# A four-stage graph network on one core: layer 5's output moved to stage A's bank, layer 4's front in streams of its own, and the periods arranged anew

**Profile.** The page is one execution under the profiler, slowest core; times in us unless marked ns, Lnnn a source line. Parts: engine busy times, 40 slices in busy tenths (PEclk is TensorE's granted clock), DMA queues, the critical chain, the costliest instruction groups (busy, mean ns, idle before and its releaser), DMA issues.

```text
span 2982.6 us, 86753 instructions
## 1 busy us (share of the span) xinstructions
PE 2845.0 (95%) x33864; PEld 2130.4 (71%) x33864; DVE 2593.1 (87%) x7450; ACT 2096.4 (70%) x6036; POOL 846.5 (28%) x1227
## 2 busy tenths in 40 slices
PE   7999999999999999999999999999999999999998
PEld 5777777777777777777777777777777776777778
DVE  5898898898898898898898898898898898988984
ACT  5677777777767767767767767767767767777763
POOL 1222322232322232322222222222222222222221
PEclk8999999999999999999999999999999999999999
DMA  6122222221222222221222222222222222222222
GB/s 205 37 50 46 50 50 44 50 53 41 50 55 41 49 57 41 47 58 41 47 58 41 48 55 44 48 54 45 47 52 47 48 50 48 49 47 49 47 45 44
DMA packets 458215, 154.80 MB, mean 52 GB/s; under 512 B 415312, under 2 KB 457808, under 8 KB 457808
## 3 DMA queue, kind: packets, MB, share of 16 engines
q1 hardware_dynamic: 457808, 149.25, 24.1%
HBM read 35.92 MB, written 12.58 MB: 16 GB/s over the span
## 4 chain that ended last, share of the span: by engine, by line
DVE 58%; PE 25%; ACT 6%; issue 6%; POOL 3%; DMA 2%; SPq 0%; DVEq 0%; ACTq 0%; POOLq 0%
PE bank_c L373 13%; DVE neg_head_max L1041 9%; DVE score L1036 8%; DVE prob_halves L1049 4%; DVE m_lo L850 4%; DVE head_min L1057 3%; DVE den_eps L904 3%; PE bank_c L560 2%; DVE delta_b L960 2%; DVE stats_a L856 2%; PE bank_b L373 2%; PE bank_a L373 2%; PE bank_b L405 2%; ACT node_b L643 1%; DMA pt_halves<-prob_halves 1%
## 5 line engine op out<-in xcount | busy, mean ns | idle before, releaser
L1190 POOL TENSOR_TENSOR prob_halves<-prob,prob_halves 128x384 f16<-128x384 f32 x512 | 469.1, 922 | 959.1 <-DVE prob_halves L1049 959.1
L767 ACT ACTIVATE prob<-score,neg_head_max 128x128 f32<-128x128 f32 x1536 | 501.8, 392 | 72.6 <-DVE neg_head_max L1041 68.3
L373 PE MATMUL bank_c<-htc_hi,w_lo 128*128 128x128 f16 x2304 | 405.5, 219 | 0.0
L373 PE MATMUL bank_c<-htc_lo,w_hi 128*128 128x128 f16 x2304 | 405.5, 219 | 0.0
L373 PE MATMUL bank_c<-htc_hi,w_hi 128*128 128x128 f16 x2304 | 405.4, 219 | 0.0
L373 PE MATMUL bank_a<-w_hi,hta_hi 128*128 128x384 f16 x1152 | 376.9, 328 | 7.4 <-ACT bank_a L638 4.2
L373 PE MATMUL bank_a<-w_lo,hta_hi 128*128 128x384 f16 x1152 | 376.5, 328 | 0.0
L1036 DVE SCALAR_TENSOR_TENSOR score<-bank_c,bias 128x384 f32<-128x384 f32 x512 | 282.0, 551 | 80.1 <-PE bank_c L560 79.6
L638 ACT ACTIVATE bank_a<-bias_rows 128x384 f32<-128x384 f32 x384 | 191.5, 499 | 186.8 <-DVE hta_lo L853 184.7
L1041 DVE TENSOR_REDUCE neg_head_max<-score 128x3 f32<-128x384 f32 x512 | 281.4, 550 | 9.0
L373 PE MATMUL bank_a<-w_hi,hta_lo 128*128 128x384 f16 x1152 | 251.3, 327 | 0.0
(11 more groups left out here) (196 smaller groups left out, 8935.5 us busy)
## 6 DMA issues: line engine op xcount, KB each, us to landing
x_in<-x SPq DMA_DIRECT2D x64, 192.0 KB, 2.4
out<-y_out SPq DMA_DIRECT2D x64, 192.0 KB, 2.2
pt_halves<-prob_halves SPq DMA_TRANSPOSE x512, 2.8
w_stage<-w_t SPq DMA_DIRECT2D x11, 576.0 KB, 5.3
adj_in<-adj SPq DMA_DIRECT2D x64, 64.0 KB, 2.1
adj_t<-adj_turned SPq DMA_DIRECT2D x64, 64.0 KB, 2.1
score<-w_t SPq DMA_DIRECT2D x4, 576.0 KB, 7.6
prob<-w_t SPq DMA_DIRECT2D x4, 576.0 KB, 7.2
```

Source lines behind the costliest of these rows:

```text
L373: mm = nc.tensor.matmul(out_ap, a, b, start=first and i == 0, stop=last and i == len(pairs_of) - 1, skip_group_check=True)
L767: ex = nc.scalar.activation(prob[:, j, c, :], score[:, j, c, :], ACT.Exp, bias=neg_head_max[:, j, c:c + 1])
L1190: P.tensor_tensor(prob_halves[:, j, 1, :, :], prob[:, j, :, :], prob_halves[:, j, 0, :, :], ALU.subtract)\
```

**Starting point.**

- time, median of 3 runs: 2987.67 us (2986.79 to 2989.04)
- profiled execution, its own time: 2984.41 us
- its span: 2982.6 us
- TensorE (PE) busy: 2845.0 us (95%), granted clock 0.996
- weight loads (PEld) busy: 2130.4 us (71%)
- VectorE (DVE) busy: 2593.1 us (87%)
- ScalarE (ACT) busy: 2096.4 us (70%)
- GpSimd (POOL) busy: 846.5 us (28%)
- layer 5's `head_out` on VectorE: nine times from 918.3 to 1278.4 us: one graph every 45.0 us

**Computes.**

```python
h = maximum(_layernorm(x), 0); x = x + _L0_gnn_ref(h, adj, ...)  # layers 0, 1: softmax(h h^T) * adj, three weights
h = maximum(_layernorm(x), 0); x = x + _L1_gnn_ref(h, adj, ...)  # layers 2, 3: left/right scores, exp, adj, layer norm
h = maximum(_layernorm(x), 0); x = x + _L2_gnn_ref(h, adj, adj, ...)  # layer 4
h = maximum(_layernorm(x), 0); x = x + _L3_gnn_ref(h, adj, ...)  # layer 5

def _L2_gnn_ref(x, spatial_encoding, edge_encoding, Wq, Wk, Wv, bv, Wo, bo):   # 12 heads of 32
    q = (x @ Wq.T).reshape(b, n, 12, 32)
    k = (x @ Wk.T).reshape(b, n, 12, 32)
    v = (x @ Wv.T + bv).reshape(b, n, 12, 32)
    bias = (spatial_encoding + edge_encoding)[:, None]
    scores = einsum('bqhd,bkhd->bhqk', q, k) * scale + bias
    row_nonzero = any(scores != 0, axis=-1, keepdims=True)
    scores = where(row_nonzero, scores, -inf)
    p = nan_to_num(softmax(scores, axis=-1))
    out = einsum('bhqk,bkhd->bqhd', p, v).reshape(b, n, h)
    return out @ Wo.T + bo

def _L3_gnn_ref(input_graph, adj, Wq, bq, Wk, bk, Wv, bv, beta):               # 12 heads of 32
    q, k, v = (split_heads(input_graph @ W + b) for W, b in ((Wq, bq), (Wk, bk), (Wv, bv)))
    scores = einsum('bhqd,bhkd->bhqk', q, k) / sqrt(32) + beta * adj_e
    scores = where(adj_e > 0, scores, -9e15)
    probs = softmax(scores, axis=-1)
    return einsum('bhqk,bhkd->bhqd', probs, v)         # heads put side by side again
```

**Modification.**

- Layer 5's output products go to bank a0 of stage A (`out_banks = (c0, a0)`), layer 4's stay in c0. TensorE may write them into a0 only once stage A of the graph three further (`OUT_LAG`) has had its attention turned and read there, and stage A of the graph after that may turn its nodes into a0 only once the output has been read.
- The values (`v_hi`, `v_lo`) have a tile for each of the two layers.
- Layer 4's front (evictions, low parts, scores) leaves the stream of stage C: on TensorE the scores join the stream `t`, on ScalarE and VectorE there is a new stream `k`. Layer 4's scores no longer wait for the output of layer 5 of the graph before. In return its exponentials, its halves and its transposes wait until layer 5 of the graph before has done with the same quad of `prob`, `prob_halves` and `pt_halves`.
- The output products signal each quad and not only the last one.
- `y_out` is one tile and not two, and the tile `zeros` is gone: the bank is cleared with the identity times 0.
- The strings of all five engines, the starts of the streams, the places of the weight splits at the start, and the places and numbers of filling matmuls that keep TensorE busy at the beginning and the end are new.

```diff
+OUT_LAG = 3
...
 ORDER = {
-    "pe": "wwcbyyyyyyyyaxxcxxxxxabxtxyyyybyaycbcayccywwcwwbwwxxxaxxxxacabxxcccawcwyybwwb",
-    "act": "aeenbgwnenmicwqwbjjjccccjbcgbcfcccbxbaecccaeewecbwcwcbcbngafeiiipbx",
-    "dve": "xpbpippaapbbabbbcjbnjjcancccbcchbccchhaahabcababbaxbqabbabbpcbapacccachcbchcchazhbabaazaaa"
-           "zaipbbapbib",
-    "pool": "haammqcbnbhhhahbhhh",
-    "sp": "ultttttttts",
+    "pe": "cwyybwwbwwcbyayyyyyyyxxcxxxxxabxtxyyyybyaybyaywwtbwwwwxxaxxccxxcxcacbaxcxccaw",
+    "act": "gwenwmicnwbjccjccjnbcbfjcgkbxccbakeknakeewebcwcwccqbbfagexipbaeieib",
+    "dve": "bbpbipppaipbabbbabcjbcacccjbccbjhaccnabhaqbkacbabaxnbhhakbbabbbaacaccbcchcchaczhhzbbpaazaa"
+           "apaaipbabxp",
+    "pool": "bmbhmnqahhbhhhhhaac",
+    "sp": "lsttttttttu",
 }
 FIRST = {
-    "pe": {"a": (0, 6), "b": (2, 0), "c": (3, 6), "t": (3, 0), "w": (0, 8), "x": (2, 0), "y": (3, 8)},
...
+    "pe": {"a": (0, 6), "b": (2, 2), "c": (3, 7), "t": (3, 0), "w": (0, 11), "x": (2, 0), "y": (3, 10)},
...
-        v_hi = sb("v_hi", [128, HEADS, HEAD + 1], f16)
-        v_lo = sb("v_lo", [128, HEADS, HEAD], f16)
+        v_hi = ring("v_hi", 2, [128, HEADS, HEAD + 1], f16)
+        v_lo = ring("v_lo", 2, [128, HEADS, HEAD], f16)
...
+        out_banks = (c0, a0)
...
@@ turn_probabilities, on the DMA queue
                     for j in range(QUADS):
                         sp.wait_ge(*prob_lo_ready.at(g, quad(4 + l, j)))
+                        if l == 0 and g:
+                            sp.wait_ge(*pv_done.at(g - 1, quad(5, j)))
@@ TensorE, chain_a
+                    if l == 0 and g > OUT_LAG:
+                        pe.wait_ge(*head_out_ready.at(g - OUT_LAG - 1, 2))
                     turned(a0, lambda c: node_a[:, c * 128:(c + 1) * 128]).then_inc(ta_done[g], 1)
@@ TensorE, start_c
+            def scores(g, k):
+                pe.wait_ge(*q_ready.at(g, k))
+                pe.wait_ge(*k_ready.at(g, k))
+                pe.wait_ge(*v_lo_ready.at(g, k))
+                for c in range(CHUNKS):
+                    for j in range(QUADS):
+                        rows = slice(j * HEAD, (j + 1) * HEAD)
+                        mm = nc.tensor.matmul(c_banks[j][:, c * 128:(c + 1) * 128], qk[rows, c, 0, :],
+                                              qk[rows, c, 1, :], start=c == 0, stop=True, skip_group_check=True)
...
                 turned(c3, lambda c: node_c[0][:, c * 128:(c + 1) * 128]).then_inc(tc_done[g], 1)
                 yield
+                scores(g, 1)
+                yield
@@ TensorE, chain_c
-                    if l == 0 and g:
-                        pe.wait_ge(*head_out_ready.at(g - 1, 2))
...
+                    if l:
+                        scores(g, k)
+                        yield
                     for j in range(QUADS):
+                        if l and j == 0:
+                            pe.wait_ge(*attn_ta_ready.at(min(g + OUT_LAG, graphs - 1), 2))
                         pe.wait_ge(*pt_landed[j].at(g, k))
                         for c in range(CHUNKS):
                             h = QUADS * c + j
-                            whole = c0[:, h * (HEAD + 1):(h + 1) * (HEAD + 1)]
-                            nc.tensor.matmul(whole, pt_halves[:, j, 0, c, :], v_hi[:, h, :], start=True, stop=False)
...
+                            whole = out_banks[l][:, h * (HEAD + 1):(h + 1) * (HEAD + 1)]
+                            nc.tensor.matmul(whole, pt_halves[:, j, 0, c, :], v_hi[l][:, h, :], start=True, stop=False)
...
@@ ScalarE, chain_c
+                        if l == 0 and g:
+                            act.wait_ge(*prob_lo_ready.at(g - 1, quad(5, j)))
@@ VectorE, probabilities_high
+                        if l == 0 and g:
+                            dve.wait_ge(*pt_landed[j].at(g - 1, 2))
```

More of the change, by code:

```diff
@@ L21 @@
 ORDER = {
-    "pe": "wwcbyyyyyyyyaxxcxxxxxabxtxyyyybyaycbcayccywwcwwbwwxxxaxxxxacabxxcccawcwyybwwb",
-    "act": "aeenbgwnenmicwqwbjjjccccjbcgbcfcccbxbaecccaeewecbwcwcbcbngafeiiipbx",
-    "dve": "xpbpippaapbbabbbcjbnjjcancccbcchbccchhaahabcababbaxbqabbabbpcbapacccachcbchcchazhbabaazaaa"
-           "zaipbbapbib",
-    "pool": "haammqcbnbhhhahbhhh",
-    "sp": "ultttttttts",
+    "pe": "cwyybwwbwwcbyayyyyyyyxxcxxxxxabxtxyyyybyaybyaywwtbwwwwxxaxxccxxcxcacbaxcxccaw",
[4 more added lines that the diff above has]
+    "sp": "lsttttttttu",
 }
 FIRST = {
[5 rows of a table removed]
[5 rows of a table added]
 }
 SPLITS = {
[L38 to L45, removed]
+    "act": [(0, -1), (0, -1), (0, -1), (0, -1), (0, -1), (0, -1), (0, -1), (0, 24),
+            (0, 27), (0, 45), (0, 46), (0, 48), (0, 59), (1, 8), (1, 16), (1, 18),
+            (1, 27), (1, 45), (2, 22)],
+    "dve": [(0, -1), (0, -1), (0, -1), (0, -1), (0, -1), (0, -1), (0, 4), (0, 72),
+            (0, 78), (0, 78), (0, 100), (1, 13), (1, 21), (1, 26), (1, 68), (1, 68),
+            (1, 68), (2, 16), (2, 65)],
+    "sp": [(0, -1), (0, -1), (0, -1), (0, 9), (0, 10), (1, 5), (1, 5), (1, 7),
+            (1, 7), (2, 10), (3, 5)],
 }
@@ L49 @@
 WARM_FIRST = {
[3 rows of a table removed]
+    (0, 69): 49, (1, 1): 8, (1, 9): 13, (1, 13): 11, (1, 29): 38, (1, 40): 11, (1, 53): 12, (1, 56): 11,
+    (1, 69): 22, (2, 11): 6, (2, 33): 16, (2, 38): 6, (2, 40): 6, (2, 47): 8, (3, 1): 8, (3, 13): 7,
 }
 WARM_LAST = {
[5 rows of a table removed]
[4 rows of a table added]
 }
@@ L98, in gnn_stack_kernel @@
         x2 = ring("x2_", 2, [128, D])
-        y_out = ring("y_out", 2, [128, D])
+        y_out = sb("y_out", [128, D])
         node_a = sb("node_a", [128, D])
@@ L105, in gnn_stack_kernel @@
         attn_ta = sb("attn_ta", [128, 2, 128])
-        zeros = sb("zeros", [128, 128])
         sides = sb("sides", [128, 2, D])
@@ L184, in gnn_stack_kernel @@
         x_loaded, adj_loaded = Signal("x_loaded", 1, 16, 2), Signal("adj_loaded", 1, 16, 4)
-        y_stored = Signal("y_stored", 1, 16, 2)
+        y_stored = Signal("y_stored", 1, 16)
         node_a_ready, ta_done = Signal("node_a_ready", 2), Signal("ta_done", 2)
@@ L225, in gnn_stack_kernel @@
         head_min_ready, zero_test_ready = Signal("head_min_ready", 2), Signal("zero_test_ready")
-        pv_done, r_head_ready, r_used_ready = Signal("pv_done", 2), Signal("r_head_ready", 2), Signal("r_used_ready")
+        pv_done, r_head_ready, r_used_ready = Signal("pv_done", 8), Signal("r_head_ready", 2), Signal("r_used_ready")
         head_out_ready = Signal("head_out_ready", 2)
@@ L290, in store @@
                 sp.wait_ge(*y_ready.at(g))
-                sp.dma_start(out[g:g + 1, :, :].rearrange("a p d -> (a p) d"), y_out[g % 2][:, :]).then_inc(y_stored[g], 16)
+                sp.dma_start(out[g:g + 1, :, :].rearrange("a p d -> (a p) d"), y_out[:, :]).then_inc(y_stored[g], 16)
             def load_weight(m):
@@ L365, in _ @@
             woven("sp", later_weights(), l=stream(loads), u=stream(loads_turned), t=stream(turn_probabilities), s=stream(stores))
-            for g in range(max(graphs - 2, 0), graphs):
-                sp.wait_ge(*y_stored.at(g))
+            sp.wait_ge(*y_stored.at(graphs - 1))
         @block.tensor
@@ L536, in weight_b @@
                     yield
+            def scores(g, k):
[7 more added lines that the diff above has]
+                                              qk[rows, c, 1, :], start=c == 0, stop=True, skip_group_check=True)
+                        if c == CHUNKS - 1:
+                            mm.then_inc(score_done[g], 1)
             def start_c(g):
@@ L551, in chain_c @@
                         yield
-                    pe.wait_ge(*q_ready.at(g, k))
-                    pe.wait_ge(*k_ready.at(g, k))
-                    pe.wait_ge(*v_lo_ready.at(g, k))
-                    if l == 0 and g:
-                        pe.wait_ge(*head_out_ready.at(g - 1, 2))
[L557 to L564, removed]
+                    if l:
+                        scores(g, k)
+                        yield
                     for j in range(QUADS):
+                        if l and j == 0:
+                            pe.wait_ge(*attn_ta_ready.at(min(g + OUT_LAG, graphs - 1), 2))
                         pe.wait_ge(*pt_landed[j].at(g, k))
@@ L568, in chain_c @@
                             h = QUADS * c + j
-                            whole = c0[:, h * (HEAD + 1):(h + 1) * (HEAD + 1)]
-                            nc.tensor.matmul(whole, pt_halves[:, j, 0, c, :], v_hi[:, h, :], start=True, stop=False)
[L571 to L575, removed]
+                            whole = out_banks[l][:, h * (HEAD + 1):(h + 1) * (HEAD + 1)]
+                            nc.tensor.matmul(whole, pt_halves[:, j, 0, c, :], v_hi[l][:, h, :], start=True, stop=False)
+                            nc.tensor.matmul(whole, pt_halves[:, j, 1, c, :], v_hi[l][:, h, :], start=False, stop=False)
+                            mm = nc.tensor.matmul(whole[:, 0:HEAD], pt_halves[:, j, 0, c, :],
+                                                  v_lo[l][:, h, :], start=False, stop=True)
```

(83 more changed lines are left out.)

**Predicted.** TensorE was taken to set the pace, busy 43.26 of 45.00 us per graph, with VectorE close behind. 2987.7 us, less 32 us won back, plus 5 us for the deeper pipeline, gave 2961 us, range 2922 to 3000 us.

**Outcome.** Faster: a run takes 2.9% less time than it did.

The changed kernel takes 2899.88 us (median of 4 runs, 2896.83 to 2902.9), the kernel before beside it 2987.23 us (median of 4, 2983.91 to 2989.04). The ratio is 0.9709 with a 95% interval of 0.9692 to 0.9726: 87.4 us less. I had forecast 2961 us and a range down to 2922 us.

The account below looks back on a forecast made before the run.

Parts of the forecast that it names:

- TensorE waits for VectorE in one part of the period, and spreading VectorE's load wins that back: TensorE's waits for htc_lo and attn_b, about 0.72 and 0.58 us per graph, shrink once VectorE's uneven load is spread.
- At most 1.74 us per graph can be won, and I estimate a third, 0.5 us, 32 us in all: Graph time 45.00 us less TensorE's busy 43.26 us leaves 1.74 us; a third won back, 32 us over 64 graphs.
- With layer 5's output in stage A's bank, layer 4's front can run earlier, and that opens the gain: Layer 4's front and scores run before layer 5's output is read, so VectorE's load can be spread; 0.5 us per graph.
- A deeper pipeline costs 5 us: Layer 5's output comes later in its period, priced at 5 us at the end.
- The transposes' gate and the bank's handover could cost 1.0 us per graph and turn the result: Waits on pt_halves and bank a0 stall TensorE 1.0 us per graph, giving 3025 us; chance of slower 0.25.

**Why the prediction was right in its direction and wrong in its size.**

**What the outcome came from.** The change gained 87 us mainly because the new orders take VectorE's instructions out of the way of GpSimd's subtraction of the probability halves. Before, a product of 128x1 that reads two tensors in SBUF (den_eps, in each of layers 0 and 1) started inside that subtraction twice per graph and ended only with it: 742 ns in place of 151. With that one product computed two steps earlier, and nothing else of the change, the kernel before took 2920.4 us, 65 us less. With the order untouched and the product written so that it reads one tensor and a scalar per partition, it took 2923.3 us, 63 us less, so it is the hold-up that costs and not the place. With the subtraction left out, the kernel before took 2865.7 us, 120 us less, and the changed kernel 2900.3 us, the same as with it. VectorE's instructions, their lengths summed, shrank by 131 us in the first case and by 12 us in the second. So the old order lost up to 120 us behind GpSimd (what the transposes gain from starting earlier is in this number and was not separated), and the new one loses little, none of which the time shows. Some of that little may be hidden by the wait for the transposes, which grew from 4.7 to 6.5 us in eight graphs.

**What the change gave back.** Layer 4's transposes wait for layer 5's products of the graph before, on the same tile; this gate is new. With a second tile the changed kernel took 2861.9 us, 38 us less. The two ends agree to 4 us: 2865.7 us for the old arrangement without the hold-ups, 2861.9 us for the new one without the gate. The gain of 87 us is thus about 120 us of hold-ups removed, less 38 us for the gate, and some 4 us for the rest. That the two effects add up so simply is arithmetic over separate runs and was not shown in one run.

**"TensorE waits for VectorE in one part of the period, and spreading VectorE's load wins that back":** right in the engine and in the place, wrong in the means. TensorE's waits for two of VectorE's results (htc_lo, the low half of stage C's turned activations, and attn_b, the attention of layers 2 and 3), 0.72 and 0.58 us per graph, are gone. But they also went in the old order with the subtraction left out, where no load had been spread.

**"At most 1.74 us per graph can be won, and I estimate a third, 0.5 us, 32 us in all":** this is the step that failed. The term measured 1.58 us per graph, 100 us over 63 graphs, three times the estimate. The third rested on no row. The ceiling was not one either: it took TensorE's busy time of 43.26 us per graph as the least possible, and with the second tile a graph takes 42.64 us. I had treated VectorE's 40.17 us per graph as work that could only be moved. It held about 2.2 us per graph that was no work (in den_eps, in delta_b, a product of 128x128 in layers 2 and 3, and in the casts of the probabilities): in the trace a held instruction shows as busy, and not as idle. Of the 7.39 us in which VectorE was busy from 1000 to 1008 us, the stretch on which I had built the argument, 1.04 us were such hold-ups (a cast of 0.67 us in place of 0.35, a delta_b of 1.00 us in place of 0.28). The rows to see it in were there, a 128x1 product of 0.63 us among others of 0.15 us.

**"With layer 5's output in stage A's bank, layer 4's front can run earlier, and that opens the gain":** not what brought the gain. With the output put back into bank c0 and the new orders kept, layer 4's front still early, the changed kernel took 2908.5 us, so the bank is worth 9 us. The tiles alone, put into the kernel before, gave 3.6 us. And the old order, with layer 4's front late, reached 2865.7 us once nothing was held up behind the subtraction. What the earlier front is worth by itself was not measured. I took the named parts of the change for its cause and passed over the reordered strings.

**"A deeper pipeline costs 5 us":** right in sign, too small. The first output came 14.5 us later.

**"The transposes' gate and the bank's handover could cost 1.0 us per graph and turn the result":** the gate is real, 0.6 us per graph by the kernel with the second tile; for the handover of the bank no wait of TensorE shows in eight graphs. I had named the right cost, but set it against a gain that was three times too small. That the result stayed faster, as forecast, is so in part luck: the gain forecast for the bank and the spreading of the load was not what came.

The Trainium skill, page "SBUF — State Buffer", section "SBUF: two separate sides", states that VectorE and GpSimd share one port pair as an exclusive lock. It says that a VectorE instruction in a mode that uses two ports, or with two inputs in SBUF against a GpSimd instruction that reads SBUF, needs that lock, and that whichever of the two starts first has it for the whole instruction. The traces agree: den_eps started at 1018.24 us and ended at 1018.87 us, the subtraction at 1018.86 us. The casts, with one tensor in SBUF, fit the rule only if they run in such a two-port mode. No run here shows the mode itself; they take 0.35 us where VectorE's other instructions of 128x384 take about 0.55. By that rule the loss could have been estimated from the timeline beforehand: 2.2 us of hold-ups per graph, 141 us over 64 graphs, against the 120 us measured.

**What to carry to other kernels.**

Look for small instructions of VectorE that take several times their usual length, and lay GpSimd's timeline beside them: an engine that is 28% busy can hold up one that sets the pace, and the share of busy time hides it. Where an instruction works on columns of 128x1, write the second operand as a scalar per partition and not as a tensor: here that cost 55 ns more and saved up to 0.7 us, 63 us in all. For a tensor of 128x128 it was no protection (attn_b, 0.37 us in place of 0.28). Moving one instruction out of the way can hand the hold-up to the next of its kind, so check the neighbours too. When a change reorders whole engines, expect the order and not the named bank or tile to be where its time comes from, and look at each newly shared buffer for a gate.

**What the runs showed of the hardware that was not expected.**

- A VectorE instruction that reads two tensors in SBUF and starts inside GpSimd's subtraction is held until that ends, whatever its size: 128x1 took up to 906 ns against 150, 128x128 up to 1005 ns against 280.
- With one tensor in SBUF it depends on the instruction. Held were the cast of 128x384 from f32 to f16 (all 45 in 2000 us of the kernel before that started with over 0.15 us of a subtraction left, up to 675 ns against 351) and the product of a 128x128 tensor with a scalar per partition (0.37 us against 0.28). Not held were the product of 128x1 with a scalar per partition (at most 208 ns), the maximum over 128x384 in f32 (100 such starts in the same 2000 us, at most 554 ns, its usual time), and instructions with one input in PSUM and one in SBUF (0.54 us in the middle of three subtractions).
- The record of a held instruction spans the hold-up, so it counts as busy time: the summed lengths of the same 7450 instructions fell by 131 us when the subtraction was left out of the kernel before.
- TensorE's busy time for the same matmuls fell from 43.0 to 42.4 us per graph as its pauses went. In these records it is not a bound.
